# Residual projection of the first graph layer: out of the preparation stage, into the convolution, from transposed nodes that are kept

## The edit

The residual projection leaves `prepare` and is made in `convolve`. The transposed tiles are not a ring of five any more: all 25 are kept, in the rooms `hi` and `mid` that `convolve` fills with edge attributes only from step 240 on, and the last one in a tile of its own (`turned`). In `prepare` PE multiplies by the left weights alone, 256 columns, DVE's add of line 812 is gone, and ACT's copy into `hout` waits for PE alone. In `convolve`, at steps 116, 120 and so on to 212, PE makes the residual projection of one node tile behind the block's product; DVE adds it to `x` two steps later, between the block's add and the other work of the step, with a wait for its own last add ahead and one for this add behind. What lay in the two rooms moves: the blank tile for `rec_c` is now an eighth as wide, and its one DMA becomes eight.

```diff
-            for k, name in enumerate(("L0_gnn_weight_l", "L0_gnn_weight_r")):
-                sp.dma_start(w[:, :, k * D:(k + 1) * D], a[name].rearrange("(k p) d -> p k d", p=P)).then_inc(s_w, 16)
+            for tile, name in ((w, "L0_gnn_weight_l"), (w_r, "L0_gnn_weight_r")):
+                sp.dma_start(tile[:, :, :], a[name].rearrange("(k p) d -> p k d", p=P)).then_inc(s_w, 16)
...
-            sp.dma_start(K["rec_c"][0:BLOCKS * P, :].rearrange("(p k) c -> p k c", p=P), blank_c[:, :, :]
-                         ).then_inc(s_filled, 16)
+            own = K["rec_c"][0:BLOCKS * P, :].rearrange("(p k) c -> p k c", p=P)
+            for k in range(0, BLOCKS, FILL):
+                sp.dma_start(own[:, k:k + FILL, :], blank_c[:, :, :]).then_inc(s_filled, 16)
...
-                        wait(act, s_h, s - U_NODE + 1)
-                        act.activation(xt[:, s % U_NODE, :, :], ps_t[:, :, :], ACT.Copy).then_inc(s_xtc, 1)
+                        act.activation(xt(s)[:, :, :], ps_t[:, :, :], ACT.Copy).then_inc(s_xtc, 1)
                     if s >= 2:
                         v = s - 2
-                        act.wait_ge(s_xadd, v + 1)
+                        act.wait_ge(s_h, v + 1)
...
-                            mm = pe.matmul(ps_h[v % 2][:, :], xt[:, v % U_NODE, h, :], w[:, h, :],
+                            mm = pe.matmul(ps_h[v % 2][:, 0:D], xt(v)[:, h, :], w[:, h, :],
                                            start=(h == 0), stop=(h == 1))
...
-                    if 2 <= s < NT + 2:
-                        v = s - 2
-                        dve.wait_ge(s_h, v + 1)
-                        o.then()
-                        dve.tensor_tensor(of(x, v), of(x, v), ps_h[v % 2][:, D:2 * D], ALU.add).then_inc(s_xadd, 1)
...
+        NODE, EVERY = 116, 4
+
+        def node_at(s):
+
+            v, r = divmod(s - NODE, EVERY)
+            return v if r == 0 and 0 <= v < NT else None
...
+                v = node_at(s)
+                if v is not None:
+                    pe.wait_ge(s_place, NT)
+                    wait(pe, s_nadd, v - NS + 1)
+                    for h in range(2):
+                        mm = pe.matmul(ps_s[v % NS][:, 0:D], turned(K, T, v)[:, h, :], T["w_r"][:, h, :],
+                                       start=(h == 0), stop=(h == 1))
+                    mm.then_inc(s_node, 1)
...
+                v = node_at(s - 2)
+                if v is not None:
+                    dve.wait_ge(s_node, v + 1)
+                    dve.wait_ge(s_add, s - LAG + 1)
+                    dve.tensor_tensor(x[:, v, :], x[:, v, :], ps_s[v % NS][:, 0:D], ALU.add).then_inc(s_nadd, 1)
+                    dve.wait_ge(s_nadd, v + 1)
```

More of the change, by code:

```diff
@@ L273, in sort_tensors, with turned @@
         cnt_i=t("cnt_i", [P, NT], I32), cmp=t("cmp", [P, PACK, NT], F32), tab_f=t("tab_f", [P, PACK], F32),
-        word_i=t("word_i", [P, 1], I32), high_i=t("high_i", [P, 1], I32))
+        word_i=t("word_i", [P, 1], I32), high_i=t("high_i", [P, 1], I32),
+        last_xt=t("last_xt", [P, 2, P], F32), w_r=t("w_r", [P, 2, D], F32))
+def turned(K, T, s):
+    if s == NT - 1:
+        return T["last_xt"]
+    half = NT // 2
+    room = K["hi" if s < half else "mid"][:, :, :].rearrange("p c e -> p (c e)").bitcast(F32)
+    return room[:, s % half * D:(s % half + 1) * D].rearrange("p (k n) -> p k n", k=2)
 def bucket_words(dve, o, T, units):
@@ L353, in prepare, with xt @@
         hout = room_t[:, at_h:at_h + U_NODE * D].rearrange("p (u d) -> p u d", d=D)
[L354 to L359, removed]
+        at_w = at_h + U_NODE * D
+        at_x = at_w + 4 * D
+        at_q = at_x + U_NODE * D
+        w = room_t[:, at_w:at_w + 2 * D].rearrange("p (k d) -> p k d", k=2)
+        bias = room_t[:, at_w + 2 * D:at_x].rearrange("p (k d) -> p k d", k=2)
+        xn = room_t[:, at_x:at_q].rearrange("p (u d) -> p u d", d=D)
+        hot_q = room_t[:, at_q:at_q + (BATCH + 1) * SLOTS].rearrange("p (k q) -> p k q", q=SLOTS)
+        FILL = BLOCKS // 8
+        blank_c = t("blank_c", [P, FILL, REC_C], F32)
+        w_r = T["w_r"]
+        def xt(s):
+            return turned(K, T, s)
         code_i, lane_i = t("code_i", [P, CHUNKS, SLOTS], I32), t("lane_i", [P, CHUNKS, SLOTS], I32)
@@ L362, in prepare @@
         blank = t("blank", [P, 4, REC_A], F32)
-        zeros = room_2[:, 2 * U_NODE * D:(2 * U_NODE + 1) * D]
+        zeros = t("zeros", [P, D], F32)
         stats, mean, var, tmp = K["stats_a"], K["mean_a"], K["var_a"], K["tmp_a"]
@@ L366, in prepare @@
         iota_n = t("iota_n", [P, P], F32)
-        at_w = at_h + U_NODE * D
-        w = room_t[:, at_w:at_w + 4 * D].rearrange("p (k d) -> p k d", k=2)
-        bias = room_t[:, at_w + 4 * D:at_w + 6 * D].rearrange("p (k d) -> p k d", k=2)
         NS = 3
@@ L385, in prepare @@
         s_var, s_std, s_bias = sem("p_var"), sem("p_std"), sem("p_bias")
-        s_xn, s_xt, s_xtc, s_h, s_xadd, s_hout = (sem("p_" + n) for n in ("xn", "xt", "xtc", "h", "xadd", "hout"))
+        s_xn, s_xt, s_xtc, s_h, s_hout = (sem("p_" + n) for n in ("xn", "xt", "xtc", "h", "hout"))
         s_hst = [sem(f"p_hst{k}") for k in range(U_NODE)]
@@ L514, in _ @@
             pool.wait_ge(s_blank, 6)
-            pool.wait_ge(s_filled, 16)
+            pool.wait_ge(s_filled, 16 * (BLOCKS // FILL))
             runs_of = K["rec_c"].rearrange("(n r) c -> n (r c)", r=RUN)
@@ L905, in convolve @@
         s_word, s_room, s_attr, s_tab = (sem("c_" + n) for n in ("word", "room", "attr", "tab"))
+        s_node, s_nadd = sem("c_node"), sem("c_nadd")
         LAG = 3
```

## The computation

```python
h = x @ weight_l
msgs = edge_val[:, None] * h[edge_col]
agg = jax.ops.segment_sum(msgs, edge_row, num_segments=N)
out = agg + bias_l
out = out + x @ weight_r + bias_r
```

## The kernel as it stood

| what | value |
|---|---|
| three runs, median (lowest to highest) | 2902.66 us (2901.64 to 2909.39) |
| the profiled execution, its own time | 2907.21 us |
| its span, first to last instruction | 2905.1 us |
| busy in the span: PE, DVE, POOL, ACT | 78%, 71%, 53%, 42% |
| mean granted TensorE clock, share of full speed | 0.827 |

### Its profile

The page is one execution under the profiler, slowest core; times in us unless marked ns, Lnnn a source line. Parts: engine busy times, 40 slices in busy tenths (PEclk is TensorE's granted clock), DMA queues, the critical chain, the costliest instruction groups (busy, mean ns, idle before and its releaser), DMA issues. The chain is left out here.

```text
span 2905.1 us, 58320 instructions
## 1 busy us (share of the span) xinstructions
PE 2278.8 (78%) x15227; PEld 1706.2 (59%) x15227; DVE 2061.7 (71%) x8090; ACT 1214.2 (42%) x4032; POOL 1530.8 (53%) x1526
## 2 busy tenths in 40 slices
PE   5996667777773799609089999999999998349994
PEld 3774233333331466405079999999999997326663
DVE  8775777666655411169069999999999998675445
ACT  1663100000001222114068888888888887721110
POOL 1234777777777777767654444444444441004441
PEclk8786775666556899859589999999999998568997
DMA  5401333533362435124033333233333333251224
GB/s 180 133 22 34 91 96 95 151 103 100 99 93 70 123 108 151 54 52 156 21 83 75 73 75 75 73 75 75 73 75 74 74 72 69 96 205 58 66 62 151
DMA packets 260534, 262.08 MB, mean 90 GB/s; under 512 B 145587, under 2 KB 213005, under 8 KB 259842
## 3 DMA queue, kind: packets, MB, share of 16 engines
q0 software_dynamic: 63808, 147.58, 19.3%
q1 hardware_dynamic: 188370, 103.29, 12.7%
q10 hardware_dynamic: 8048, 7.57, 0.8%
HBM read 196.23 MB, written 62.07 MB: 89 GB/s over the span
## 5 line engine op out<-in xcount | busy, mean ns | idle before, releaser
L1834 POOL DMA_INDIRECT l_rows<-xl_tab,l_ra x440 | 461.7, 1049 | 502.2 <-DMA l_ra<-rec_a 396.7
L966 PE MATMUL c_ps<-room_a 128*128 128x256 f32 x864 | 429.4, 608 | 176.2 <-DVE room_a L1093 85.3
L945 POOL DMA_INDIRECT room_a<-h_tab,c_rec x432 | 453.5, 1050 | 135.0 <-issue 96.0
L856 POOL DMA_INDIRECT rec_a<-room_a x390 | 382.3, 980 | 119.2 <-issue 117.7
L966 PEld LDWEIGHTS c_ps<-room_a 128*128 128x128 f32 x864 | 193.8, 274 | 411.8 <-DVE room_a L1093 270.3
L1978 DVE CUSTOM_DVE_ANT_0 l_junk<-l_ps_lb,l_pen 128x256 bf16<-128x256 f32 x880 | 319.0, 418 | 6.3 <-PE l_ps_lb L1940 4.4
L1100 DVE TENSOR_TENSOR x_sb<-x_sb,c_ps 128x256 f32 x432 | 181.7, 421 | 181.5 <-PE c_ps L966 169.1
L1897 PE MATMUL l_bank_l<-g_att_d,l_rz 128*128 128x4 f32 x1760 | 238.3, 256 | 5.2 <-ACT l_rz L1884 3.1
L1872 ACT ACTIVATE l_val<-l_rows,l_val 128x64 f32<-128x64 f32 x880 | 234.1, 337 | 7.1
L1862 ACT ACTIVATE g_acc<-g_acc,l_cexp x880 | 233.9, 345 | 1.2 <-issue 1.2
L1897 PEld LDWEIGHTS l_bank_l<-g_att_d,l_rz 128*128 128x128 f32 x1760 | 219.3, 191 | 22.1 <-ACT l_rz L1884 7.5
(11 more groups left out here) (526 smaller groups left out, 5685.5 us busy)
## 6 DMA issues: line engine op xcount, KB each, us to landing
m_w<-in_L_ffn_w SPq DMA_DIRECT2D x16, 1024.0 KB, 7.9
rec_a<-p_blank SPq DMA_DIRECT2D x110, 102.0 KB
l_ra<-rec_a SPq DMA_DIRECT2D x220, 51.0 KB, 2.1
e_w<-in_L_ffn_W SPq DMA_DIRECT2D x16, 512.0 KB, 10.2
l_rows<-xl_tab,l_ra POOLq DMA_INDIRECT x440
room_a<-h_tab,c_rec POOLq DMA_INDIRECT x432, 2.8
xrr_tab<-q_xrr SPq DMA_DIRECT2D x25, 256.0 KB, 2.6
f_xrr<-xrr_tab SPq DMA_DIRECT2D x5, 1280.0 KB, 13.7
```

The costliest lines, as they stand in the source:

```text
L856: pool.indirect_dma_start(K["rec_a"], bass.IndirectOffsetOnAxis(ap=K["stage_i"][:, u, k:k + 1], axis=0), K["stage_r"][:, u, k, :], None).t ...
L945: pool.indirect_dma_start(rows[:, u, :], None, K["h_tab"], bass.IndirectOffsetOnAxis(ap=rec[:, n % RSLOTS, k, 0:1].bitcast(I32), axis=0)). ...
L966: pe.matmul(ps[s % NB][:, :], hot[:, u, :], rows[:, u, :], start=True, stop=True).then_inc(s_agg, 1)
L1834: pool.indirect_dma_start(rows[:, u, j, :], None, K["xl_tab"], bass.IndirectOffsetOnAxis(ap=ra[:, u, j, A_SRC:A_SRC + 1].bitcast(I32), axi ...
```

## Expected

It took PE to bound `prepare` and POOL's gathers `convolve`. Terms -0.7 (to batch 13), -14.8 (rest of loop) and +2 (`convolve`) sum to -13.5 us, from the 2902.66 median to 2889 us; range 2875 to 2901.

## Measured

New time over old: 0.9948, so faster.

| | kernel before | changed kernel |
|---|---|---|
| time, median of nine runs each (lowest to highest) | 2902.66 us (2897.65 to 2909.39) | 2885.69 us (2877.23 to 2898.67) |
| the profiled execution, its own time | 2907.21 us | 2885.02 us |
| its span | 2905.1 us | 2883.3 us |

The ratio is 0.9948, 95% interval 0.9931 to 0.9966: faster by 17.0 us at the medians, 2885.69 against the 2889 forecast. The profiled spans differ by 21.8 us, and that is the difference to be found in the two traces; it is larger than 17.0 mainly because the profiled execution of the kernel before took 4.5 us more than its median.

The account below looks back on a forecast made before the run.

Parts of the forecast that it names:

- main step: Loop of `prepare` from batch 13 on: less PE work each period, pause and spell length unchanged, -14.8 us.
- the three terms: -0.7 us up to batch 13, -14.8 from there to the end of the `prepare` loop, +2 in `convolve`.
- The loop's term: `prepare` from batch 13 to loop end: four groups of four projections, 4 x 3.7 = -14.8 us, bounds -18.8 to -10.8.
- The gate: `prepare`: ACT's sixth copy into `hout` awaits the first `h_tab` store, delayed 3.4 us by eight fills; batch 13 gains only 0.7.
- The pause: PE idle at `places` in `prepare`: stays 3.2 us within 0.2, as DVE comes 2.1 us sooner and PE 1.9.
- The columns: `prepare` projections halved from 512 to 256 columns, saving 0.94 us fast or 1.81 slow each, 3.7 us a period.
- `convolve`: Added node matmuls (1.4 or 2.1 us per node) and DVE adds, mostly hidden by POOL: +2 us, ends 0 and +24.
- The opening: Before the `prepare` loop: smaller fill tile, DVE up to 1.5 us sooner, but 0 on the path, being ahead of the gate.
- The rival "the clock stays up": `prepare` loop: pauses too short for a clock fall, DVE binds, period some 22 us, total 2869 us; chance 0.09.
- buffers that run out: `convolve`: PE late by 12 us or so at the attribute load, POOL stands some 10 us, total 2897; chance 0.15.
- PE slow through steps 116 to 212: `convolve`: four-step pace 6.4 us, not POOL's 5.0; buffers absorb 11 of 35 us, +24, total 2911; chance 0.08.

## Review

### Why the prediction was right, and where its steps were not

The time was right, 2885.69 in 2875 to 2901, and so was the sign. Its main step had the wrong mechanism, and that the sum came out near is in part luck. Taken term by term from the two traces, the change won 3.2 us up to batch 13 (0.7 was forecast), 19.4 from there to the loop's end (14.8, with 18.8 as the bound) and 0.8 in `convolve` (a loss of 2), and lost 1.6 behind it: 21.8 us, against 13.5. So each of the three terms left out part of the gain. The loop's term came as near as it did because two misses inside it pull against each other: the columns were priced too high, the add and the slow spell too low.

- **The gate** was there, with an ACT wait of 8.49 us, and moving the fills gave 10 us at the loop's end. That "all that the first ten batches win is lost" holds for most of it: batch 13 restarts at 121.99 with the fills moved and at 130.07 without, so 8.1 of 11.3 us of lead were lost. But "seven more are 3.4 us, and every later issue of SP moves by as much" failed: the issue of the store moved by 0.14 us, and one fill in place of eight gained nothing. Batch 13 restarts 3.25 us sooner, not 0.7, close to the lower end of 4.1 that stood for no shift of the store.
- **The pause** "stays, within 0.2 us, and the clock still falls in it", and "I take the spell's length as unchanged". This is the step that failed. The pause went from 3.2 to 2.4 us. The two shifts that were to cancel, 2.1 us for DVE and 1.9 for PE, can be read from the table: without wait and add the pause falls by 2.6 us (3.2 to 0.6), and with half the columns it grows by 1.8 (0.6 to 2.4). So PE's shift was right, and DVE's was half a microsecond too small. The clock still fell, but with the gate gone for 6.8 us where it had been 13.7. From batch 13 to the loop's end the change won 19.4 us (105.5 against 124.8), not 14.8; without the gate the period fell by 6.6 us, not 3.7.
- **The columns** were given all of the 3.7 us. The matmuls did shrink about as forecast, to 1.03 and 1.91 us for a projection (0.94 and 1.81), but little of that reaches the period. With the clock up and the add gone, halving the columns is worth 1.0 us a period (22.46 to 21.45). With the pause unfilled it is worth 0.2 (24.2 to 24.0): the shorter PE work comes back as a longer pause and a longer slow time. The periods with the clock up, 25.11 before and 21.45 after, do differ by the 3.7 of the forecast, but 2.65 of that belong to DVE's wait and add, which the forecast took to shift the pause only.
- **`convolve`** was put at +2 and cost nothing that the runs can tell. "Two cost 1.4 or 2.1" took twice the pace of a whole step while PE catches up; the trace has 1.02 us for a node's matmuls at the fast level.
- **The opening** won 2.8 us in the profiled execution, against "up to 1.5". First batches of the kernels here start at 69.18 to 69.92 with the large blank tile and at 67.09 to 68.07 with the small one. How much of the 2.8 the smaller blank tile made, no run separates. It is part of the lead of which the gate took most.
- **The rival "the clock stays up"** came in part and was the better account of the loop. Its estimate of a period "some 22" was met by 21.6 with the pause filled. The argument against it rested on the fall at 259.1, a microsecond after the last matmul. That PE stood until `convolve` and shows nothing of a pause of 1 us that ends: pauses of 0.6 to 0.9 us, with one of 0.41 behind them, left the clock up in three of five periods. So the fall at 259.1 was a weak argument against this rival. The Trainium skill (TensorE: Matmul & The Clock Gate, section "HAM oscillation — how this bites in real kernels") says that a wait which recurs in each turn of a loop, if long enough, brings the clock down each turn. The trace agrees in part: with pauses of 2.4 us the clock fell in each turn. But pauses of 0.58 us, with 0.41 behind them, were followed by a fall in two turns of five and by none in the others, so here the length of the pause alone does not decide.
- The two other rivals, buffers that run out and PE slow through steps 116 to 212, did not occur: even 25 nodes in a row left POOL as it was.

The kernel with all edits (fills behind stores, all long pauses filled) runs at 2857.46 us, 0.9831 of the kernel before, and is faster than both the kernel before and the changed one.

### What to carry to other kernels

Where TensorE pauses once in each turn of a loop and its clock falls each time, cost an edit by what it does to the pause as well, and not only by the work it takes off: 0.4 us of VectorE work ahead of the pause cost more here than half of a projection's columns. Before removing TensorE work, try adding some that nobody reads into the pause; it is a few lines, and it tells how much of a gain is the clock's. Then compare turns in which the clock stayed up: what still differs there is not the clock's. And look for the gate behind the one that an edit opens: here a store behind 4 MB of fills that nobody was in a hurry for took back 10 us or more.

### What the runs showed that I had not expected

- The slow spell can differ much from kernel to kernel: 13.7 us behind 3.2 us of idle PE, 6.8 behind 2.4, and 6.8 in two of five periods behind 0.6 to 0.9. The pause alone does not set it: in the changed kernel a spell of 17.1 us goes with a pause of 2.66 and one of 6.8 with a pause of 2.65, and with the add alone 34.1 us go with 3.07. What else sets it, no run here separates.
- The fall can come after the pause, with PE at work again: at 148.4, 2.5 us after the restart at 145.98.
- A kernel with twice the columns in its projections ran no slower than one with half (2866.54 against 2875.73 us), since it kept the clock at 0.93 in place of 0.86 from 98 to 194 us.
